# Splitting the keys of batches 2 and 3 on ScalarE and VectorE, not on GpSimd

### What is the reference?

```python
x = x + _L0_xattn_ref(_layernorm(x), ctx)                 # fp8-rounded product
x = x + _L0_ffn_ref(_layernorm(x), gate_w, gate_up, down) # 64 experts, 4 per token
x = x + _L1_xattn_ref(_layernorm(x), ctx, ctx)            # causal attention, 16 heads
x = x + _L1_ffn_ref(_layernorm(x), w1, b1, g, b, w2, b2)  # ternary weights, 256-1024-256
# _mha: scores = einsum('bhqd,bhkd->bhqk', qh, kh) / sqrt(hd); causal; softmax; @ vh
```

### What was edited?

GpSimd's `late_keys` goes. ScalarE's `key_parts` and VectorE's `key_rest`, which split batches 0 and 1, are called for batches 2 and 3 too, beside experts 48 to 63: ScalarE's six copies of a batch in six of eight turns, VectorE's two subtractions in two of eight. For this ScalarE's loop over the last two turns is unrolled. TensorE's turns of the late keys wait on the counter of ScalarE's copies.

```diff
--- before.py
+++ after.py
@@ -598,38 +598,6 @@
                                         bounds_check=TOKENS - 1, oob_is_err=False) \
                     .then_inc(sem(f"rows_loaded{e % XBUF}"), 16)
 
-            r4 = kr.rearrange("p (r d) -> p r d", d=HD)
-
-            def late_keys(b, n):
-
-                Kv = K6[b % 2].rearrange("p (r c d) -> p r c d", c=PARTS, d=HD)
-                k4 = ctx_c[:, b * TPB * D:(b + 1) * TPB * D].rearrange("p (r d) -> p r d", d=HD)
-                o = 8 * (b - 2)
-                if n == 0:
-                    pool.wait_ge(sem("ctx_again"), 16)
-                    pool.wait_ge(sem("kT_copied"), UNROLL * (b - 1))
-                    pool.tensor_copy(Kv[:, :, 0, :], k4).then_inc(sem("late_split"), 1)
-                    pool.wait_ge(sem("late_split"), o + 1)
-                if n == 1:
-                    if b == 2:
-                        pool.wait_ge(sem("k_parts"), 12)
-                    pool.tensor_tensor(r4, k4, Kv[:, :, 0, :], ALU.subtract).then_inc(sem("late_split"), 1)
-                if n == 2:
-                    pool.tensor_copy(Kv[:, :, 3, :], Kv[:, :, 0, :]).then_inc(sem("late_split"), 1)
-                    pool.wait_ge(sem("late_split"), o + 2)
-                if n == 3:
-                    pool.tensor_copy(Kv[:, :, 1, :], r4).then_inc(sem("late_split"), 1)
-                    pool.wait_ge(sem("late_split"), o + 4)
-                if n == 4:
-                    pool.tensor_tensor(r4, r4, Kv[:, :, 1, :], ALU.subtract).then_inc(sem("late_split"), 1)
-                if n == 5:
-                    pool.tensor_copy(Kv[:, :, 5, :], Kv[:, :, 0, :]).then_inc(sem("late_split"), 1)
-                if n == 6:
-                    pool.tensor_copy(Kv[:, :, 4, :], Kv[:, :, 1, :]).then_inc(sem("late_split"), 1)
-                    pool.wait_ge(sem("late_split"), o + 5)
-                if n == 7:
-                    pool.tensor_copy(Kv[:, :, 2, :], r4).then_inc(sem("late_split"), 1)
-
             made = sem("values_made")
             pool.wait_ge(sem("rows_stored"), 16 * BATCH)
             pool.wait_ge(sem("ids_ready"), 1)
@@ -642,12 +610,8 @@
                     pool.wait_ge(made, i + 1)
                     pool.affine_select(out=head_of[:], in_=head_of[:], compare_op=ALU.not_equal, fill=1.0, base=-HEADS * i,
                                        pattern=[[-1, HEADS]], channel_multiplier=1).then_inc(made, 1)
-                if e >= KEYS_LATE and e % 2 == 1:
-                    late_keys(2, (e - KEYS_LATE) // 2)
 
             pool.wait_ge(sem("y_done"), VALUE_FREE)
-            for n in range(8):
-                late_keys(3, n)
             pool.memset(shift_b, 0.0).then_inc(made, 1)
             pool.wait_ge(made, P // HEADS + 1)
             pool.tensor_copy(SEL.rearrange("p (h q) -> p h q", h=HEADS),
@@ -972,7 +936,7 @@
             Kv = [k.rearrange("p (t h r) -> p t h r", t=TPB, h=HEADS) for k in K6]
             for i in range(8):
                 if i % 4 == 0:
-                    pe.wait_ge(sem("late_split"), 8 * (i // 4 + 1))
+                    pe.wait_ge(sem("k_parts"), 6 * (i // 4 + 3))
                 if i < 2:
                     pe.wait_ge(sem("xT_copied"), EXPERTS)
                 elif i < 4:
@@ -1273,9 +1237,11 @@
 
             def key_parts(b, n):
 
-                Kv = K6[b].rearrange("p (r c d) -> p r c d", c=PARTS, d=HD)
+                Kv = K6[b % 2].rearrange("p (r c d) -> p r c d", c=PARTS, d=HD)
                 k4 = ctx_c[:, b * TPB * D:(b + 1) * TPB * D].rearrange("p (r d) -> p r d", d=HD)
                 r4 = kr.rearrange("p (r d) -> p r d", d=HD)
+                if n == 0 and b >= 2:
+                    act.wait_ge(sem("kT_copied"), UNROLL * (b - 1))
                 if n == 0:
                     act.wait_ge(sem("ctx_again"), 16)
                     ins = act.copy(Kv[:, :, 0, :], k4)
@@ -1309,10 +1275,11 @@
                 w, n = (w1f, w2f)[u // SUM_PARTS], KB * INNER // SUM_PARTS
                 act.activation(magnitudes[:, u * n:(u + 1) * n], w[:, (u % SUM_PARTS) * n:(u % SUM_PARTS + 1) * n],
                                ACT.Abs, accum_out=wabs[:, u:u + 1]).then_inc(sem("wabs_ready"), 1)
-            with act.Fori(SUM_TURN + 1, EXPERTS // UNROLL) as turn:
-                for u in range(UNROLL):
-                    for lag, step in enumerate(STEPS):
-                        step(turn * UNROLL + (u - lag), (u - lag) % UNROLL, True)
+            for s in range(KEYS_LATE, EXPERTS):
+                for lag, step in enumerate(STEPS):
+                    step(s - lag, s - lag, True)
+                if s % UNROLL < 6:
+                    key_parts(2 + (s - KEYS_LATE) // UNROLL, s % UNROLL)
             silu(EXPERTS - 1, EXPERTS - 1, True)
 
             act.wait_ge(sem("flag_ready"), 1)
@@ -1749,6 +1716,8 @@
                         step(s - lag, s - lag, True)
                     if lag == 2 and s < SUM_TURN * UNROLL and s % UNROLL in (1, 4):
                         key_rest(s // UNROLL - SPLIT_TURN, s % UNROLL // 3)
+                    if lag == 2 and KEYS_LATE <= s < EXPERTS and s % UNROLL in (1, 4):
+                        key_rest(2 + (s - KEYS_LATE) // UNROLL, s % UNROLL // 3)
                     if lag == 2 and s >= KEY_TURN * UNROLL:
                         if s >= WEIGHT_TURN * UNROLL:
                             ternary(s - WEIGHT_TURN * UNROLL)
```

### What did one profiled run look like?

The page is one execution under the profiler, slowest core; times in us unless marked ns, Lnnn a source line. Parts: engine busy times, 40 slices in busy tenths (PEclk is TensorE's granted clock), DMA queues, the critical chain, the costliest instruction groups (busy, mean ns, idle before and its releaser), DMA issues. The chain is left out here.

```text
span 399.9 us, 7846 instructions
## 1 busy us (share of the span) xinstructions
PE 256.3 (64%) x2655; PEld 207.9 (52%) x2655; DVE 270.3 (68%) x760; ACT 208.5 (52%) x451; POOL 183.1 (46%) x203
## 2 busy tenths in 40 slices
PE   0024538647979999998234298957888787571614
PEld 0013427546868999986223186725666565340303
DVE  3767987441434566696275946798897888869673
ACT  1135434462433666542421447459868965958562
POOL 2222355438875767889874597840401041050000
PEclk9999999999999999999755669989989999985555
DMA  7999990009897577443137111100000000000000
GB/s 260 313 305 282 272 255 27 27 22 286 222 328 226 156 235 237 121 123 109 42 96 245 53 54 53 56 2 2 2 2 26 2 2 29 0 2 0 26 1 26
DMA packets 33127, 45.27 MB, mean 113 GB/s; under 512 B 3264, under 2 KB 29120, under 8 KB 33088
## 3 DMA queue, kind: packets, MB, share of 16 engines
q1 hardware_dynamic: 28480, 34.28, 29.6%
q0 software_dynamic: 4608, 10.49, 9.1%
HBM read 36.37 MB, written 8.39 MB: 112 GB/s over the span
## 5 line engine op out<-in xcount | busy, mean ns | idle before, releaser
L596 POOL DMA_INDIRECT xe<-token_rows,ids x64 | 64.3, 1005 | 31.8 <-issue 15.5
L890 PE MATMUL bank<-xeT,arena 128*96 128x96 f32 x512 | 56.1, 254 | 0.0
L890 PEld LDWEIGHTS bank<-xeT,arena 128*96 128x96 f32 x512 | 50.9, 171 | 0.1
L1680 DVE TENSOR_TENSOR hTe<-sg,bank 96x96 f32<-96x96 f32 x64 | 16.0, 249 | 39.3 <-PE bank L900 31.6
L900 PE MATMUL bank<-arena,hTe 96*96 96x256 f32 x128 | 39.2, 389 | 3.8 <-DVE ye L1689 3.8
L687 POOL DMA_INDIRECT arena<-expert_rows,slot x32 | 32.8, 1025 | 17.6 <-DVE x L1813 8.4
L1055 PE MATMUL bank<-arena 96*128 96x128 bf16 x192 | 33.6, 229 | 9.9 <-ACT arena L1354 9.3
L1879 DVE TENSOR_REDUCE snm<-bank 128x2 f32<-128x512 f32 (+1 forms) x48 | 31.8, 687 | 10.1 <-PE bank L1030 9.6
L1029 PE MATMUL bank<-arena 96*128 96x128 bf16 (+1 forms) x128 | 26.1, 276 | 15.8 <-DVE snm L1879 9.2
L1255 ACT COPY xeT<-bank 128x192 f32<-128x192 f32 x64 | 20.3, 318 | 27.6 <-PE bank L880 25.6
L1057 PE MATMUL bank<-arena 128*128 128x128 bf16 x192 | 33.4, 228 | 0.0
(11 more groups left out here) (253 smaller groups left out, 708.0 us busy)
## 6 DMA issues: line engine op xcount, KB each, us to landing
arena<-in_L_ffn_gate_up_proj SPq DMA_DIRECT2D x6, 1536.0 KB, 17.5
expert_rows<-ye SPq DMA_DIRECT2D x64, 96.0 KB
arena<-in_L_ffn_down_proj SPq DMA_DIRECT2D x6, 768.0 KB, 17.3
arena<-in_L_ffn_gate_up_proj SPq DMA_DIRECT2D x4, 768.0 KB, 7.0
arena<-in_ctx SPq DMA_DIRECT2D x2, 1024.0 KB, 8.5
arena<-in_L_ffn_w SPq DMA_DIRECT2D x4, 512.0 KB, 5.7
arena<-in_L_ffn_down_proj SPq DMA_DIRECT2D x4, 384.0 KB, 8.5
x<-in_x SPq DMA_DIRECT2D x1, 1024.0 KB, 5.7
```

Source lines behind the costliest of these rows:

```text
L596: pool.indirect_dma_start(out=xe[0:SLOTS, e % XBUF, :], out_offset=None, in_=xn_rows, in_offset=bass.IndirectOffsetOnAxis(ap=ids[:, e:e + ...
L890: ins = pe.matmul(bank[2 + u % 2][0:INTER, half * SLOTS:(half + 1) * SLOTS], arena[:, bass.ds(e * EW + (2 * k + half) * INTER, INTER)], xe ...
```

### How fast was the old version?

| what | value |
| --- | --- |
| median of 3 runs | 402.07 us (400.68 to 404.51) |
| profiled execution, its own time | 402.4 us |
| span in the profile | 399.9 us |
| PE, DVE, ACT, POOL busy | 256.3, 270.3, 208.5, 183.1 us |
| instructions | 7846 |

### What happened to the run time?

Faster: a run takes 0.53% less time than it did.

| kernel | median | runs |
| --- | --- | --- |
| before | 402.71 us | 16 (399.99 to 405.47) |
| after the change | 400.68 us | 16 (398.45 to 402.83) |

The ratio is 0.9947, with a 95% interval of 0.9921 to 0.9973. The change gains about 2 us, half a per cent: half of the 4.2 us that was forecast.

A forecast was written before the change was run, and what follows sets the result against it. TensorE was taken as the limit up to 184 us and GpSimd behind the experts; 402.07 - 3.8 (earlier first gather) - 0.4 (experts ending sooner) gives 397.8 us, range 394.8 to 401.6.

The forecast's parts named there:

- GpSimd sets the start of the second half: Behind the experts: GpSimd splits batch 3 until 188.42 us, makes the values, starts the first gather at 194.78.
- VectorE and TensorE were said to have nothing between the experts and the gathered rows: Before the first gathered rows: VectorE idle for 7.56 us before 200.36, TensorE without work until the first combined rows.
- The gather waits for the last expert's store, 2.8 us: -3.8 us: First gather: store issued at 188.2 lands near 191.0, so the gather moves from 194.78 to about 191.0, -3.8 us.
- The experts end at most 0.5 us sooner or later; I take -0.4: End of the experts: GpSimd's splits no longer delay fetches or slow VectorE's rounding passes; at most 0.5 us, taken as -0.4.
- Split work on VectorE: 2.7 us where it has 2.0 idle; ScalarE has room: Last sixteen experts: four subtractions of 0.68 us on VectorE; twelve copies on ScalarE, 8.2 us in 11.6 idle.
- ScalarE's and VectorE's queues waiting for each other for 8 us in all: Experts' loop, strongest way to slower: each expert takes half a microsecond more, kernel 406 us; chance of slower 0.07.
- TensorE's clock gains and loses nothing: Behind the gathers: TensorE's clock, down at 0.5 there, gains and loses nothing in the sum.

The follow-up runs named there:

- no late splits: Changed kernel with the keys of batches 2 and 3 not split at all, measuring a part only: 400.43 us against 403.6 before, ratio 0.9922.
- long copy last: Changed kernel with GpSimd's 1.88 us copy put behind the four pairs of fills and copies: 399.62 us against 403.6 before, ratio 0.9864.
- long copy twice: Changed kernel with GpSimd's 1.88 us copy made twice in a row: 402.26 us against 403.01 before, ratio 0.9971.
- late values: Changed kernel with GpSimd making the values only after VectorE's last rounding pass: 398.4 us, ratio 0.9876; repeated, 398.81 us, ratio 0.9898.

### Why was the prediction half wrong?

**The main cause.** The first gather, GpSimd's fetch of the experts' stored rows for the tokens, starts the second half of the kernel. Taking the splitting of the last keys from GpSimd's queue removed 3.7 us between the end of the experts and this gather, and 1.7 us of it was given back, because the experts ended later. Behind its last fetch for the experts GpSimd now went straight to making the values (selector and value blocks for the attention), and its 1.88 us copy of 128x2048 elements came to lie beside VectorE's rounding pass of the ternary weights, which took 2.69 us in place of 0.68. TensorE waited 1.6 us for VectorE's next copy of an expert's output. With nothing changed but that GpSimd makes the values behind the last such pass, the pass took 0.68 us, the stretch of the last experts (from ScalarE's last sum of weight magnitudes to VectorE's last output copy) fell from 26.68 to 24.68 us, the first gather came 2.0 us sooner, and the kernel took 398.4 and, repeated beside the changed kernel, 398.81 us against its 401.01.

**"GpSimd sets the start of the second half."** Right for the kernel before: its last output copy ended at 188.19 us and the first gather started at 194.78, 6.6 us later, with GpSimd busy throughout. After the change GpSimd idled 5.26 us before that gather. One reading beside it was wrong and cost nothing: VectorE and TensorE were said to have nothing between the experts and the gathered rows, but before the change TensorE was busy for 3.75 of the 6.60 us from 188.20 to 194.80 with its turns (transposes) of the keys of batches 2 and 3, and VectorE copied their results four times; its 7.56 us of idle time begin behind these.

**"The gather waits for the last expert's store, 2.8 us: -3.8 us."** Right. From the end of VectorE's last output copy to the first gather it is 194.05 - 191.12 = 2.93 us now, 6.59 before: -3.7 us. In the profiles of all kernels without GpSimd's late splits this distance is 2.90 to 2.96 us, whatever GpSimd did before it.

**"The experts end at most 0.5 us sooner or later; I take -0.4."** This is the step that failed. The stretch from ScalarE's last sum of magnitudes to the last output copy went from 25.01 to 26.68 us, +1.67. The prediction looked at what left GpSimd's queue beside VectorE's passes and not at what moved up into its place. What left are splits of the kernel before, beside which two passes had taken 1.33 and 0.94 us:

```profile
168.91 1.17 POOL L624 TENSOR_TENSOR arena<-arena 128x512 f32<-128x512 f32 x1
...
173.73 0.98 POOL L626 COPY arena<-arena 128x512 bf16<-128x512 bf16 x1
```

```profile
169.30 1.33 DVE L1742 TENSOR_SCALAR arena<-arena 128x1024 f32<-128x1024 f32 x1
...
173.31 0.94 DVE L1742 TENSOR_SCALAR arena<-arena 128x1024 f32<-128x1024 f32 x1
```

What moved up is the making of the values, with the 1.88 us copy; the sum put nothing for it, and it cost 26.68 - 24.68 = 2.0 us. Where nothing of GpSimd's but its fetches lies beside the passes the stretch is 24.68 us, 0.33 less than before, so -0.4 was a good price for the exchange of the splits alone. The whole sum is -3.66 + 1.67 = -1.99 us, and the medians fell by 2.03; that they agree so closely is partly luck, as each of the two kernels' runs spread over more than 4 us.

The Trainium skill, "SBUF — State Buffer", section "Who interferes with whom", says that VectorE's two-port modes and GpSimd contend for a shared pair of ports, that whoever issues first holds it for the whole instruction and the other blocks fully, and that PE and ACT never wait for anyone at these ports. The traces agree in the main: a pass that starts 0.2 us behind the start of the 1.88 us copy takes 2.69 or 2.72 us, one beside two fills of 0.33 and 0.54 us takes 1.58, and ScalarE's copies at 180.40 and 181.85 us keep their 0.6 us next to the held pass. An estimate by that rule: the pass waits for the 1.67 us left of the copy and takes 2.35 us. It took 2.69 us, 0.34 more, because the fill right behind the copy held it too: it ended at 182.81 us, 0.55 us behind the fill's end (181.75 + 0.51 = 182.26). The held passes of the other kernels end 0.55 us behind a GpSimd instruction as well: 179.58 behind a fill's end at 179.03 (no late splits), 181.67 behind 181.12 (long copy last), 185.24 behind 184.69 (long copy twice), and there the pass before it 182.47 behind the first copy's end at 181.92. In that last case GpSimd waited for a semaphore between its two copies, and the pass came in between; why a fill right behind a copy goes ahead of the waiting pass, no run shows. With the copy's length in the trace of before, the rule would have given most of the price of one such meeting; that they meet had to be read from the order of GpSimd's queue.

**"Split work on VectorE: 2.7 us where it has 2.0 idle; ScalarE has room."** Right in size, as far as one kernel shows it: with the late splits left out altogether the stretch was 0.9 us shorter (25.79 against 26.68), and the pass was held up all the same, 2.72 us. The four subtractions took 0.68 us each. The danger that was named, ScalarE's and VectorE's queues waiting for each other for 8 us in all, did not come.

**"TensorE's clock gains and loses nothing."** Borne out in the sum. From the first gather to the end of the span is 205.1 us before and 205.9 us in the changed kernel's first profile, 204.1 in its second; the two executions of the changed kernel differ by more than either does from before. In the first of them TensorE's turns of these keys took 5.37 us in place of 3.75, at a mean granted clock of 0.80 from 188.2 to 194.8 us against 1.00 before; the gather does not wait for them.

**The range.** 394.8 to 401.6 held the 400.68 us, and the outcome is the one that was given a chance of 0.41 (within 1%), not the one given 0.52 (faster by over 1%). The size of the gain, 4.2 us forecast and 2.0 measured, was off by the hold-up.

### What carries over to other kernels?

When work leaves an engine's queue, list what stands behind it in that queue and where it will now run: the later work moves up and gets new neighbours, and here that took back half of the gain. Between GpSimd and VectorE ask for the longest single GpSimd instruction and for what follows it at once: a VectorE pass that met the one of 1.88 us was held for 2.0 us, one that met two short fills for 0.9. A later start can be the faster one. When an engine no longer sets the path, still check its work against the neighbours it disturbs: here GpSimd had 5 us of idle time and still cost 2 us.

### What did the runs show that was not expected?

- The hold-up goes both ways. While VectorE ran a subtraction and rounding passes close behind each other, GpSimd's copy of 128x512 took 1.76 us and its fetches up to 2.56 us, against 0.60 and 0.96 alone. A fetch took 2.56 us in the kernel with late values too, and cost nothing there that shows (its stretch was the shortest of all). The likely reason, not tested, is that the fetches have eight buffers and run ahead of their use.
- The hold-up repeats closely. In two profiles of the changed kernel, taken at different times, the pass took 2.69 us both times and the stretches were 26.68 and 26.67 us, while the start of the stretch moved by 0.8 us between them.
